# Spreading gate/up tiles and down products over the states of a scan: a state-space layer with a gated feed-forward on one core

## The edit

Tiles of a unit go to slots 8 to 20, that is, to slots 8 to 15 of one unit and 0 to 4 of the next (ScalarE and VectorE take each one slot later), in two PSUM banks. Down products of a unit go to slots 12 to 22 for the first block of tokens and 23 to 26 for the second, all in one bank. Transposes of y and all projections share the fourth bank, and transposes of the normalised rows use the tile banks. In each slot TensorE does its tiles first, then transposes and projections, then down products; VectorE's and ScalarE's small steps move by one slot or so. ScalarE's tanh waits, tile by tile, for the down products of the unit before that read the same hidden tile.

```diff
-TILE_SLOT = tuple(7 + k * 9 // HT for k in range(HT))
-TILE_BANK = (0, 1, 2)
-DOWN_BANK = (1, 3)
-TURN_BANK = (2, 0)
-ROWS_BANK = 3
+TILE_SLOT = (8, 9, 10, 11, 11, 12, 13, 14, 14, 15, 16, 16, 17, 18, 19, 20)
+DOWN_SLOT = ((12, 13, 13, 14, 14, 15, 16, 16, 17, 17, 18, 18, 19, 20, 21, 22),
+             (23, 23, 23, 23, 23, 23, 24, 24, 24, 24, 25, 25, 25, 26, 26, 26))
+TILE_BANK = (0, 1)
+DOWN_BANK = 2
+TURN_BANK = 3
...
+        def due(slots, u, n, inside):
+            now = [(u - 1, k) for k, s in enumerate(slots) if s == n and (inside or 0 <= u - 1 < UNITS)]
+            return now + [(u - 2, k) for k, s in enumerate(slots) if s == n + NST and (inside or 0 <= u - 2 < UNITS)]
...
-                    if jp == 4 and downs:
+                    if jp == PAIRS - 2 and downs:
...
-            def project_in(u, i):
+            def project_in(u, i, turns):
                 pe.wait_ge(ctx_loaded, 16 * (u + 1))
-                wait(pe, conv_step, 2 * (TAPS - 1) * u + (TAPS - 1) * i)
-                if i == 0 and (not isinstance(u, int) or u >= 3):
-                    pe.wait_ge(out_ready, 2 * (u - 3) + 1)
+                if i == 1:
+                    wait(pe, conv_step, 2 * (TAPS - 1) * u + TAPS - 1 if not isinstance(u, int) or u > 0 else 0)
+                elif turns:
+                    pe.wait_ge(x2_ready, 2 * (u - 1))
+                else:
+                    wait(pe, dt_read, 2 * u)
...
             def project_x(u):
                 pe.wait_ge(u_ready, u + 1)
-                wait(pe, dt_read, 2 * u)
-                if not isinstance(u, int) or u >= 3:
-                    pe.wait_ge(out_ready, 2 * (u - 2))
                 for et in range(ET):
-                    mm = nc.tensor.matmul(ps[ROWS_BANK][0:RANK + 2 * NST, 0:L], wx[:, et, :], u2[:, et, :],
+                    mm = nc.tensor.matmul(ps[TURN_BANK][0:RANK + 2 * NST, 0:L], wx[:, et, :], u2[:, et, :],
                                           start=(et == 0), stop=(et == ET - 1))
...
-                wait(pe, dt_read, 2 * u + i)
+                if i == 1 and not (isinstance(u, int) and u == 0):
+                    pe.wait_ge(dt_read, 2 * u + 1)
...
+            def transpose_y(v, t):
+                if t == 0:
+                    pe.wait_ge(yg_ready, v + 1)
+                    pe.wait_ge(dt_read, min(2 * (v + 2), 2 * UNITS) if isinstance(v, int) else 2 * (v + 2))
+                else:
+                    pe.wait_ge(x2_ready, 2 * v + 1)
+                for et in range(ET):
+                    mm = nc.tensor.transpose(ps[TURN_BANK][:, et * P:(et + 1) * P],
+                                             gate[:, et, t * P:(t + 1) * P], ident[:])
+                mm.then_inc(yt_done, 1)
+            def transpose_norm(v, t):
+                pe.wait_ge(xh_ready, 2 * v + t + 1)
+                wait(pe, gu_ready, HT * (v - 1) + HT - 1 + t if not isinstance(v, int) or v > 0 else 0)
+                for k in range(DT):
+                    mm = nc.tensor.transpose(ps[TILE_BANK[t]][:, k * P:(k + 1) * P], rows[:, t, k * P:(k + 1) * P],
+                                             ident[:])
+                mm.then_inc(xht_done, 1)
+            def down(w, t, tile):
+                pe.wait_ge(gu_ready, HT * w + tile + 1)
                 if tile == 0:
+                    wait(pe, out_ready, 2 * w + t)
+                mm = nc.tensor.matmul(ps[DOWN_BANK][:], gu[:, tile, t * P:(t + 1) * P], wd[:, tile, :],
+                                      start=(tile == 0), stop=(tile == HT - 1))
+                if t == 1 or tile == HT - 1:
+                    mm.then_inc(down_done, 1)
+            def feed(v, tile):
...
+                if tile == 0:
                     pe.wait_ge(xlow_ready, 2 * (v + 1))
-                elif tile == 1 and prepares:
-                    pe.wait_ge(conv_step, 2 * (TAPS - 1) * (v + 3))
-                elif tile == 1:
-                    pe.wait_ge(out_ready, 2 * (v - 1) + 1)
-                elif tile > 2:
-                    pe.wait_ge(gu_ready, HT * v + tile - 2)
+                wait(pe, gu_ready, HT * v + tile - 1)
                 pe.wait_ge(wlow_loaded[tile % LOWS], 16 * (HT // LOWS * v + tile // LOWS + 1))
-                bank = ps[TILE_BANK[tile % 3]]
+                bank = ps[TILE_BANK[tile % 2]]
...
+                for n in range(NST):
+                    for v, tile in due(TILE_SLOT, u, n, inside):
+                        if not inside and v == 0 and tile == 0:
+                            pe.wait_ge(high_made, HT)
+                        feed(v, tile)
+                    if turns and n in (2, 3):
+                        transpose_y(u - 1, n - 2)
+                    if prepares and n in (4, 6):
+                        project_in(u + 1, (n - 4) // 2, turns)
+                    if turns and n == 6:
+                        transpose_norm(u - 1, 0)
+                        transpose_norm(u - 1, 1)
+                    if prepares and n == 9:
                         project_x(u + 1)
-                    if prepares and tile in (5, 7):
-                        project_dt(u + 1, (tile - 5) // 2)
+                    if prepares and n in (11, 12):
+                        project_dt(u + 1, n - 11)
+                    for t in range(TT):
+                        for w, tile in due(DOWN_SLOT[t], u, n, inside):
+                            if not inside and w == 0 and t == 0 and tile == 0:
+                                pe.wait_ge(wd_loaded, 16 * PAIRS)
+                            down(w, t, tile)
...
+                if not isinstance(v, int) or v > 0:
+                    act.wait_ge(down_done, (HT + 1) * (v - 1) + tile + 2)
+                nc.scalar.activation(gu[:, tile, :], ps[TILE_BANK[tile % 2]][:, 0:L], ACT.Tanh, scale=0.5
                                      ).then_inc(tanh_ready, 1)
...
+                    for v, tile in due(tuple(s + 1 for s in TILE_SLOT), u, n, inside):
+                        tanh_gate(v, tile, inside or v < UNITS - 1 or tile < HT - LOWS)
+                    if prepares and n in (5, 7):
+                        take_in(u + 1, 1 - h, (n - 5) // 2)
+                    if turns and n == 5:
                         norm_y(u - 1, 1 - h)
-                    if turns and n == 5:
-                        take_norm(u - 1)
-                    if prepares and n in (4, 6):
-                        take_in(u + 1, 1 - h, (n - 4) // 2)
-                    if prepares and n == 7:
+                    if turns and n == 7:
+                        take_norm(u - 1, 0)
+                        take_norm(u - 1, 1)
+                    if prepares and n == 8:
                         tanh_u(u + 1)
-                    if scans and n == 8:
+                    if scans and n == 9:
                         norm_z(u, h, b)
                         tanh_z(u)
-                    if prepares and n == 9:
+                    if prepares and n == 10:
                         take_rows(u + 1)
                         start_acc(u + 1, 1 - h)
-                    if prepares and n in (10, 11):
-                        soften(u + 1, 1 - h, n - 10)
-                    if prepares and n == 12:
+                    if prepares and n in (12, 13):
+                        soften(u + 1, 1 - h, n - 12)
+                    if prepares and n == 13:
                         soften_more(u + 1)
-                    for tile in range(HT):
-                        if turns and TILE_SLOT[tile] == n:
-                            tanh_gate(u - 1, tile, inside or u < UNITS or tile < HT - LOWS)
...
+            def take_low(v, t):
+                if t == 0:
+                    wait(dve, gateup_done, HT * v)
+                dve.wait_ge(xht_ready, 2 * v + t + 1)
+                nc.vector.tensor_tensor(xlow[:, :, t * P:(t + 1) * P],
+                                        ps[TILE_BANK[t]][:].rearrange("p (k l) -> p k l", k=DT),
...
-                    here = [tile for tile in range(HT) if turns and TILE_SLOT[tile] == n]
+                    here = due(tuple(s + 1 for s in TILE_SLOT), u, n, inside)
                     if scans:
                         feed_state(u, n)
                     for i in range(2):
                         if i < len(here):
-                            silu_gate(u - 1, here[i])
+                            silu_gate(*here[i])
                         if scans:
                             scan(u, h, b, n, i)
                         if i < len(here):
-                            times_up(u - 1, here[i])
+                            times_up(*here[i])
                     if not inside and u == 0 and n < 12 and n % 2 == 1:
                         split_low(DVE_LATE_SPLITS[n // 2])
                     if turns and n == 1:
                         gate_y(u - 1, 1 - h)
-                    if turns and n == 2:
-                        add_y(u - 1, 1 - h, b if h else b - 1)
+                    if turns and n in (2, 3):
+                        add_y(u - 1, 1 - h, b if h else b - 1, n - 2)
```

(113 more changed lines are left out.)

## The program it belongs to

```python
def reference(x, ctx_1024, ...):
    # state-space layer, z = layernorm(x), hidden = ctx_1024
    x_ = einsum('ed,bld->bel', in_proj_w, hidden)          # 512 channels
    u = silu(causal_conv4(x_, conv_w) + conv_b)
    x_dbl = einsum('ke,bel->bkl', x_proj_w, u)             # 16 + 16 + 16 rows
    delta = softplus(einsum('er,brl->bel', dt_proj_w, dt_lo) + dt_proj_b)
    # for every time step, 16 states:
    state = state * exp(delta * A) + (delta * u) * B
    y = sum_n(state * C) + D * u
    x = x + swapaxes(y * silu(z), 1, 2)
    # feed-forward
    h = layernorm(x)
    return x + (silu(h @ w_gate.T) * (h @ w_up.T)) @ w_down.T
```

## Baseline

| | |
|---|---|
| time, median of 3 runs | 1004.9 us (1002.23 to 1005.84) |
| profiled execution, its own time | 1008.06 us |
| its span in the trace | 1006.2 us |
| TensorE matmuls busy | 740.8 us (74%), granted clock 0.87 on average |
| VectorE busy | 761.1 us (76%) |
| GpSimd busy | 587.5 us (58%) |
| ScalarE busy | 441.6 us (44%) |
| chain that ended last | VectorE 37%, TensorE 30%, issue 15%, ScalarE 10% |

### Its profile

One profiled execution on the slowest core, in us unless ns is written; L12 is line 12 of the kernel. 1 busy time (PEld: TensorE's weight loads), 2 busy tenths in 40 slices (PEclk: granted clock), 3 DMA queues, 4 the chain that ended last, 5 costly groups with the idle time before them and its releaser, 6 DMA issues.

```text
span 1006.2 us, 12468 instructions
## 1 busy us (share of the span) xinstructions
PE 740.8 (74%) x3968; PEld 571.3 (57%) x3968; DVE 761.1 (76%) x1051; ACT 441.6 (44%) x1004; POOL 587.5 (58%) x350
## 2 busy tenths in 40 slices
PE   2301201797789897797689887798689898999998
PEld 1201101787358754686359844687359855974983
DVE  2489989887978698787988787877988798882220
ACT  2575634554345643554355633554355634431110
POOL 1656797555855677456865587446865588671000
PEclk9555555898989898998998998989999998999999
DMA  6585594477327843388327843478327845880520
GB/s 247 189 311 148 167 293 114 116 240 238 96 57 205 264 150 83 108 245 254 96 54 213 264 134 85 131 224 258 89 59 214 261 129 114 264 250 14 180 80 21
DMA packets 59795, 167.49 MB, mean 166 GB/s; under 512 B 6976, under 2 KB 7360, under 8 KB 59728
## 3 DMA queue, kind: packets, MB, share of 16 engines
q1 hardware_dynamic: 33808, 72.28, 21.7%
q10 hardware_dynamic: 17856, 65.02, 18.6%
q0 software_dynamic: 8064, 29.36, 15.6%
HBM read 124.43 MB, written 12.85 MB: 136 GB/s over the span
## 4 chain that ended last, share of the span: by engine, by line
DVE 37%; PE 30%; issue 15%; ACT 10%; POOL 3%; DMA 2%; ACTq 2%; DVEq 1%; SPq 1%; POOLq 0%
PE ps L464 15%; PE ps L438 11%; DVE st L902 10%; DVE st L883 6%; DVE st L897 6%; PE ps L380 3%; DVE gu L955 2%; ACTq L628 2%; DVE gu L949 2%; ACT ps_da L608 1%; DVE ps L839 1%; DVE gate L910 1%; ACT gu L633 1%; POOL st L751 1%; DVE u L847 1%
## 5 line engine op out<-in xcount | busy, mean ns | idle before, releaser
L751 POOL TENSOR_TENSOR st<-st,crow 128x1024 f32<-128x1024 f32 x128 | 324.7, 2546 | 278.0 <-DVE st L902 140.8
L464 PE MATMUL ps<-xhigh,whigh 128*128 128x256 f32 x1024 | 306.4, 299 | 64.0 <-DVE gu L955 28.4
L608 ACT ACTIVATE ps_da<-delta,decay 128x255 f32<-128x255 f32 (+1 forms) x512 | 221.6, 468 | 223.2 <-DVE st L902 129.5
L464 PE MATMUL ps<-xlow,whigh 128*128 128x256 f32 x1024 | 301.1, 294 | 0.0
L464 PE MATMUL ps<-xhigh,wlow 128*128 128x256 f32 x1024 | 301.0, 294 | 0.0
L464 PEld LDWEIGHTS ps<-xhigh,whigh 128*128 128x128 f32 x1024 | 206.8, 202 | 75.8 <-issue 33.6
L438 PE MATMUL ps<-wd,gu 128*128 128x512 f32 x512 | 231.6, 608 | 5.5 <-DVE gu L955 5.5
L464 PEld LDWEIGHTS ps<-xlow,whigh 128*128 128x128 f32 x1024 | 207.0, 202 | 0.0
L464 PEld LDWEIGHTS ps<-xhigh,wlow 128*128 128x128 f32 x1024 | 206.0, 201 | 0.0
L902 DVE TENSOR_TENSOR_SCAN st<-ps_da,carry,st 128x256 f32<-128x256 f32 x256 | 174.6, 733 | 6.5 <-ACT ps_da L608 3.4
L438 PEld LDWEIGHTS ps<-wd,gu 128*128 128x128 f32 x512 | 99.6, 197 | 122.4 <-issue 114.4
(11 more groups left out here) (73 smaller groups left out, 557.5 us busy)
## 6 DMA issues: line engine op xcount, KB each, us to landing
wlow<-low_parts ACTq DMA_DIRECT2D x124, 512.0 KB, 4.7
acc<-st POOLq DMA_DIRECT2D x56, 512.0 KB, 5.8
brow<-bc_rows SPq DMA_DIRECT2D x64, 256.0 KB, 4.2
crow<-bc_rows SPq DMA_DIRECT2D x64, 256.0 KB, 3.4
gu<-in_w_gu SPq DMA_DIRECT2D x10, 512.0 KB, 5.6
low_parts<-gu SPq DMA_DIRECT2D x10, 512.0 KB, 4.5
xch<-in_x SPq DMA_DIRECT2D x4, 1024.0 KB, 11.8
wd<-in_w_down SPq DMA_DIRECT2D x8, 512.0 KB, 5.4
```

The source lines that it names most:

```text
L464: mm = nc.tensor.matmul(bank[:, i * L:(i + 1) * L], weights, data[:, k, :], start=(k == 0 and m == 0), stop=(k == DT - 1 and m == 2))
L608: a = nc.scalar.activation(ps_da[i][:, e, 1 - h:], delta[h][:, et, 1 - h:], ACT.Exp, scale=decay[:, et, n:n + 1])
L751: nc.gpsimd.tensor_tensor(s[:], s[:], crow[n // 2 % 2][:, n % 2:n % 2 + 1, :].broadcast_to([P, ET, L]), ALU.mult).then_inc(scaled, 1)
```

## Forecast, written ahead of the run

Neither TensorE nor VectorE was taken as full: they wait for each other in turn, with TensorE's 95.7 us a unit as floor. 1005 - 58 (VectorE's waits) + 8 (banks and slack) = 955 us, between 922 and 1005 us.

## On the chip

The edit saved 3.5% of the run time.

The kernel after takes 969.1 us (median of 4, 966.3 to 971.5) against 1004.7 us (median of 4): a ratio of 0.965, 95% interval 0.962 to 0.968. That is 35.5 us, where 50 were forecast; the range of 922 to 1005 us held it.

What follows compares the result with a forecast made beforehand.

Steps and rivals of the forecast that it cites:

- allowance: Units of the loop: two tile banks and a slack of one state give back 8 us of the gain.
- Step one: VectorE's waits for tiles and normalised rows, 16.6 us a unit: half go by spreading tiles, 8.3 us a unit.
- Step two: The 8.3 us a unit is gained over the seven units that scan beside tiles: 58 us.
- Step three: Tail after the last scans: little change, 39.7 us of left-over tiles and down products for 39.3 us.
- The strongest way to the other side: Two banks stop TensorE, low clock, tiles 4.64 us not 2.90, some 117 us a unit: 1033 us; slower had 0.15.

## Review

### Why the forecast was right, and for which reasons it was not

**The main cause.** The direction and the range were right, but not for the reason given. The gain is what removing some of TensorE's waits is worth, and spreading the tiles is not needed for it: the old kernel with only those waits removed, its tiles in their old slots and its three tile banks kept, gave a ratio of 0.966 (0.963 to 0.969); the whole change gave 0.965 (0.962 to 0.968). There are two groups of waits. First, two at the start kept unit 0 back: the second half of its input projection waited 7.6 us for VectorE's convolution of the first half, and the second half of its step-size projection 9.7 us for ScalarE. With only these taken out, the old kernel took 987.5 us instead of 1004.6, and with only these put back, the new one took 981.7 us (a ratio of 0.980) instead of 969.1. Second, the transposes of the normalised rows stood behind twelve down products and a projection: with only these transposes moved ahead, the old kernel took 978.6 us. By the medians the two were worth 17 and 26 us alone and 34 us together. The new placement of tiles and down products adds nothing to them that these runs can show: the old kernel with both edits has 526.4 us in units 2 to 6, where the new one has 533.1, and what the new one saves in units 0 and 1 (17.8 us) it pays back at the end (20.9 us).

The start is shown in both kernels. The rows are shown in the old one only. Not tried: putting the transposes back behind the down products inside the new schedule; that the other 20 us or so come from the rows there is inferred from VectorE's wait for them, 8.4 us in two units before and none after. In the sixth unit after, the rows are written at 580.84 us and their transposes start 7.6 us later, behind a projection that waits for a convolution, where it was 15.9 us before. But VectorE also takes the rows two slots later than before (slot 7 instead of 5), which may by itself be why it no longer waits; no run separates the two.

```profile
579.33 1.51 ACT L636 ACTIVATE gate<-x,ynb,yr 128x512 f32<-128x512 f32 x2
588.46 1.91 PE L433 MATMUL ps<-ident,gate 128*128 128x128 f32 x8
598.90 1.28 DVE L938 TENSOR_TENSOR xlow<-ps,xhigh 128x512 fp32r<-128x512 f32 x2
```

In the forecast's own terms, the units were to give 58 us, an allowance was to take back 8, and start and end were to stay. In the two profiled spans units 1 to 7 gave 40.7 us, the start and unit 0 gave 16.2, and the end took back 20.6.

**Step one, "half of VectorE's 16.6 us of waits a unit go": wrong in what it named, too large in size.** It took the wait for tiles (24.8 us in two units) as the big one to win. That wait is 22.0 us after. The wait for the rows, which the forecast lumped in with it, went entirely, and waits for the down products of 5.4 us came in their place. Two units became 9.6 us shorter, not 16.6; they took 221.8 us before, since the 226 us that the forecast read as two units are a wider stretch. The forecast's ground, that each state would then carry about a sixteenth of TensorE's work, did not hold. The tiles still arrive late because TensorE idles in slots 4 and 5, 19.1 us in two units, with a projection at the head of its program that waits for a convolution, and is overfull later, when the down products of the second block and the tiles follow: with 14 of the down products of the second block cut to an eighth of their width, the tile waits of one unit fell from 9.6 to 5.9 us. These two slices of the sixth unit after, the first in slots 4 to 6 and the second in slots 12 to 14, show both sides (columns: busy us of PE, PEld, DVE, ACT and POOL, granted clock, DMA share, GB/s):

```profile
576.50:586.50 10.00, 1.62 (x4) 1.35 (x5) 9.71 (x16) 5.82 (x13) 8.88 (x6) 0.72 0.68 170
...
626.50:636.50 10.00, 10.00 (x65) 8.28 (x64) 8.21 (x14) 7.94 (x17) 5.79 (x5) 1.00 0.97 275
```

Spreading is not useless within the new schedule: with its two tile banks and the down products among the tiles, but the tiles packed into eight slots, the kernel took 1023.8 us. There the spread makes up for what other parts of the new placement cost; down products next to the tiles and one tile bank less are the candidates, and no run separates them. The old placement, without either, did as well. The 8 us that the forecast allowed for two banks and a slack of one state were not measured by themselves.

**Step two, "over the seven units that scan beside tiles": near in the sum by chance.** Units 1 to 7 gained 40.7 us, where 58 less the allowance of 8 was forecast. But 15.3 us of this is unit 1, which now runs ten tiles instead of sixteen: deferred work, paid at the end. Units 2 to 6, the steady part, gained 23.7 us, 4.7 us each.

**Step three, "the end does not change": the term that was mis-sized.** The forecast set 39.7 us of left-over work after against 39.3 us before. The end grew by 20.6 us. The 11.8 us of tiles that it counted before ended at 897.4 us, just as the last scan slot began: they ran under the scans and were not left over. Counted at the same point, six tiles more and six down products fewer give 17.4 - 5.2 = 12.2 us more work. After the change about eight tiles of the unit before are left, six by the new slots and two by delay. TensorE is the limit there, busy for 123.4 of 129.3 us, so deferred tiles cost their full 2.9 us each.

**What was not seen at all: the start.** The new wait conditions for unit 0 stand in the diff, and the old waits stand in the timeline of the first 50 us; they gave 12.0 of the 36.5 us between the two profiled spans. Unit 0 itself became 4.2 us shorter, and stayed so with the two waits put back; the runs do not show why.

**The strongest way to the other side** was that two banks would stop TensorE before almost every tile, and a low clock make each tile take 4.64 us. It did not come: the granted clock over two units is 0.93, against 0.92 in the same two before, and in the chain after only the first tile of a unit is slow:

```profile
706.77 4.63 PE ps L463 x24
...
714.83 2.87 PE ps L463 x24
```

### What to carry to other kernels

When a rescheduling changes many things at once, look first for the work that stands ready behind other work in an engine's fixed order, and move only that: here, in the old kernel, one short group of transposes, moved forward, was worth 26 us, and relaxing two start waits whose banks were not shared was worth 12 to 17. A wait that looks small (6 us) may hold up the step behind it, that step another engine, and the clock of that engine with it; follow it one step further before calling it harmless. For a pipeline's end, count the matmuls left on the limiting engine at the last scan, at the same point in both kernels.

### What was not expected of the hardware

The clock falls and comes back within one tile. In the seventh unit after, TensorE waits 10.4 us up to 692.10 us; then come a projection, transposes, seven down products and 2.4 us more of waiting. The granted clock is 0.50 from 686.7 us, 1.00 from 696.8 us, and 0.50 again from 707.1 us, in the first tile, up to 710.4 us. In the 10.2 us before this second fall TensorE was busy for 7.0 (us, PE busy, granted clock, DMA share, GB/s):

```profile
686.70:696.70 10.00, 4.60 (x13) 0.50 0.23 60
696.80:707.00 10.20, 7.00 (x20) 1.00 0.35 78
707.10:710.40 3.30, 3.30 (x18) 0.50 0.29 94
710.50:720.00 9.50, 9.50 (x49) 1.00 0.64 171
```

The matmuls of this tile start 0.21 us apart from the third on, and 0.12 us apart from the nineteenth on (timeline of TensorE):

```profile
709.88 0.41 PE L463 MATMUL ps<-xhigh,whigh 128*128 128x256 f32 x1
710.09 0.41 PE L463 MATMUL ps<-xlow,whigh 128*128 128x256 f32 x1
710.31 0.38 PE L463 MATMUL ps<-xhigh,wlow 128*128 128x256 f32 x1
710.52 0.29 PE L463 MATMUL ps<-xhigh,whigh 128*128 128x256 f32 x1
710.64 0.28 PE L463 MATMUL ps<-xlow,whigh 128*128 128x256 f32 x1
```

That is the step from 1.2 to 2.4 GHz; it costs the first tile 1.8 us (4.63 against 2.87) in the sixth unit and in the seventh. The Trainium skill, "TensorE: Matmul & The Clock Gate", section "Part 1: The HAM clock gate (the "warmup" mystery)", says that the throttled level is the default, that activity releases it, and that the ratio it measured in three kernels is only ever one of two; the trace agrees, with granted clocks of 0.50 and 1.00 and spacings of 0.21 and 0.12 us.

That a ready group of transposes waits 15.9 us behind the rest of one projection, twelve down products and a second projection is what the same page of the Trainium skill describes, section "Part 3: Packing small matmuls — row/col tiling", where matmuls start and end in program order, and only weight loads may be pulled ahead of running matmuls. The trace agrees: in the sixth unit before, the rows are written at 613.95 us and the transposes start at 629.83 us, with no matmul out of order between.
